# A mixture-of-experts layer whose results are added to the output in memory instead of in a last pass

### Which function is being tuned?

```python
def _L0_ffn_ref(x, norm_w, router_w, gate_w, up_w, down_w):
    residual = x
    xf = _rms_norm(x, norm_w).reshape(-1, D)
    probs = softmax(xf @ router_w.T)
    _, top_idx = top_k(probs, 2)
    sel = one_hot(top_idx, N_EXPERTS).sum(axis=1)
    comb_w = probs * sel
    g = einsum('td,efd->tef', xf, gate_w)
    u = einsum('td,efd->tef', xf, up_w)
    h = silu(g) * u * comb_w[:, :, None]
    y = einsum('tef,edf->td', h, down_w)
    return y.reshape(B, S, D) + residual

h = concat([patch_embed(x), txt], axis=1)
h = h + attn(layernorm(h), ...)          # attn itself adds its input
h = h + _L0_ffn_ref(layernorm(h), ...)
```

### What does the change do?

The output in memory gets 128 spare rows ahead of it. In the attention loop SyncE stores the residual rows to the output as they are ready, and zeros to the spare rows. The softmax is made for each chunk there, its two weights travel in the scattered row, and the reciprocal square root is made with Ln and Exp on ScalarE. In the slot loop the results are multiplied with the weights where they leave PSUM; GpSimd's indirect store adds them to the output rows, and waits for the store before it. The last pass is taken out.

```diff
             def std2(c):
-                nc.scalar.activation(sq[:, 0, 0:nt(c)], v, ACT.Sqrt, bias=cst[:, C_EPS:C_EPS + 1])
-                nc.scalar.activation(sq[:, 1, 0:nt(c)], v, ACT.Sqrt, scale=1.0 + RMS_EPS,
-                                     bias=cst[:, C_EPS + 1:C_EPS + 2]).then_inc(s_sd2, 1)
+                nc.scalar.activation(sq[:, 0, 0:nt(c)], v, ACT.Ln, bias=cst[:, C_EPS:C_EPS + 1])
+                nc.scalar.activation(sq[:, 1, 0:nt(c)], v, ACT.Ln, scale=1.0 + RMS_EPS,
+                                     bias=cst[:, C_EPS + 1:C_EPS + 2]).then_inc(s_ln2, 1)
+                act.wait_ge(s_ln2, c + 1)
+                nc.scalar.activation(rs[:, c, :, 0:nt(c)], sq[:, :, 0:nt(c)], ACT.Exp, scale=-0.5).then_inc(s_sd2, 1)
+
+            def softmax_exp(c):
+                act.wait_ge(s_ex, c + 1)
+                nc.scalar.activation(te[:, 0:nt(c), :], te[:, 0:nt(c), :], ACT.Exp).then_inc(s_exp, 1)
...
+            def residual_out(c):
+                sp.wait_ge(s_upd, min(TILES, 4 * c + 4))
+                for q in range(TQ):
+                    sp.dma_start(out_q[q][:, 4 * c:4 * c + nt(c), :], hres3[32 * q:32 * q + 32, 4 * c:4 * c + nt(c), :]
+                                 ).then_inc(s_base, 16)
...
             def scale2(c):
-                st.link(v.reciprocal(rs[:, c, :, 0:n], sq[:, :, 0:n]))
                 st.mark(v.tensor_scalar(a2[:, c, 0:n], rs[:, c, 0, 0:n], 1.0, None, ALU.add))
                 v.scalar_tensor_tensor(out=bb[:, c, :, 0:n], ...).then_inc(s_s2, 1)
+                st.link(v.tensor_tensor(te[:, 0:n, :], top8[:, 0:n, :], top8[:, 0:n, 0:1].to_broadcast([P, n, 8]), ALU.subtract))
+                v.tensor_tensor(te[:, 0:n, :], te[:, 0:n, :], rs[:, c, 1, 0:n].unsqueeze(2).to_broadcast([P, n, 8]),
+                                ALU.mult).then_inc(s_ex, 1)
                 v.wait_ge(s_s2, c + 1)
+
+            def weights(c):
+                n, x = nt(c), c % XBUF
+                v.wait_ge(s_exp, c + 1)
+                st.link(v.tensor_reduce(esum[:, 0:n], te[:, 0:n, :], AX.X, ALU.add))
+                st.mark(v.reciprocal(esum[:, 0:n], esum[:, 0:n]))
+                st.link(v.tensor_tensor(te[:, 0:n, 2], te[:, 0:n, 1], te[:, 0:n, 0], ALU.subtract))
+                if c >= XBUF:
+                    for j in range(n):
+                        v.wait_ge(s_scat[x][j], scattered(c))
+                st.mark(v.tensor_tensor(xfd[x][:, 0:n, D + 1], te[:, 0:n, 2], esum[:, 0:n], ALU.mult))
+                v.tensor_tensor(xfd[x][:, 0:n, D + 2], te[:, 0:n, 0], esum[:, 0:n], ALU.mult).then_inc(s_wt, 1)
+                st.wait()
...
                 residual(c)
                 sums(c)
+                if c:
+                    weights(c - 1)
                 picks(c)
...
             def scatter(c):
                 pool.wait_ge(s_pos, c + 1)
                 for j in range(nt(c)):
                     pool.wait_ge(s_xf, 4 * c + j + 1)
+                    if j == 0:
+                        pool.wait_ge(s_wt, c + 1)
...
             def store(k, b):
                 pool.wait_ge(s_y, k + 1)
-                pool.tensor_copy(dnow[b][:], dest[:, bass.ds(k, 1)]).then_inc(s_dnow, 1)
+                pool.tensor_copy(dnow[b][:], slotw[:, bass.ds(2 * k + 1, 1)]).then_inc(s_dnow, 1)
+                if not isinstance(k, int) or k:
+                    pool.wait_ge(s_ys[1 - b], 8 * (k + b))
                 pool.wait_ge(s_dnow, k + 1)
                 pool.nop(nofuse=True)
-                pool.indirect_dma_start(ydram, bass.IndirectOffsetOnAxis(ap=dnow[b][:], axis=0),
-                                        ysb[b][:], None).then_inc(s_ys[b], 16)
+                pool.indirect_dma_start(out, bass.IndirectOffsetOnAxis(ap=dnow[b][:], axis=0),
+                                        ysb[b][:], None, compute_op=ALU.add).then_inc(s_ys[b], 16)
...
+            pool.wait_ge(s_pad, 16)
+            pool.wait_ge(s_base, 16 * TQ * CHUNKS)
...
-                    v.scalar_tensor_tensor(out=dest[:, bass.ds(k + 2, 1)], in0=xs[b][:, 2 * P:2 * P + 1],
+                    v.scalar_tensor_tensor(out=pickw[b][:, 0:1], in0=xs[b][:, 2 * P:2 * P + 1],
                                            scalar=slotf[:, 0, bass.ds(k + 2, 1)],
-                                           in1=xs[b][:, 2 * P + 1 + b:2 * P + 2 + b],
-                                           op0=ALU.not_equal, op1=ALU.add).then_inc(s_dest, 1)
+                                           in1=xs[b][:, 2 * P + 1:2 * P + 2],
+                                           op0=ALU.not_equal, op1=ALU.mult).then_inc(s_pickw, 1)
+                    v.wait_ge(s_pickw, k + 3)
+                    v.tensor_tensor(slotw[:, bass.ds(2 * k + 4, 2)], pickw[b][:], xs[b][:, 2 * P + 2:2 * P + 4],
+                                    ALU.add).then_inc(s_slotw, 1)
...
-                    nc.scalar.copy(ylo[o][:], bank[6 + o][:, D:2 * D]).then_inc(s_ylo, 1)
+                    act.wait_ge(s_slotw, k)
+                    nc.scalar.activation(ylo[o][:], bank[6 + o][:, D:2 * D], ACT.Copy,
+                                         scale=slotw[:, bass.ds(2 * k - 2, 1)]).then_inc(s_ylo, 1)
...
-                    v.tensor_tensor(ysb[o][:], bank[6 + o][:, 0:D], ylo[o][:], ALU.add).then_inc(s_y, 1)
+                    v.scalar_tensor_tensor(out=ysb[o][:], in0=bank[6 + o][:, 0:D], scalar=slotw[:, bass.ds(2 * k - 2, 1)],
+                                           in1=ylo[o][:], op0=ALU.mult, op1=ALU.add).then_inc(s_y, 1)
...
-            v.wait_ge(s_upd, TILES)
-            for n in range(TILES):
-                if n % GROUP == 0:
-                    v.wait_ge(s_yg[n // GROUP], 16)
-                if n % 2 == 0:
-                    pair = range(n, min(n + 2, TILES))
-                    for k in range(2):
-                        for a in pair:
-                            t, y = hres[:, D * a:D * (a + 1)], yall[:, 2 * D * a + D * k:2 * D * a + D * k + D]
-                            ins = v.scalar_tensor_tensor(out=t, in0=y, scalar=wts[:, 2 * a + k:2 * a + k + 1], in1=t,
-                                                         op0=ALU.mult, op1=ALU.add)
```

More of the change, by code:

```diff
@@ L57 @@
 C_PAD = C_DEST + TILES
-C_EPS = C_PAD + 2
+C_EPS = C_PAD + 1
 C_SEL = C_EPS + 2
@@ L66 @@
 EARLY = (0, 1, 2, 5, 6)
-DROW = D + 3
+DROW = D + 4
 TOKENS = B * SEQ
-GROUP = 4
+PADR = P
 XC = D + NE
@@ L178, in build @@
         ylo = [at(f"ylo{i}", [P, D], F32, r_ffn + 17920 + 768 * i) for i in range(2)]
-        yall = at("yall", [P, TILES * 2 * D], F32, r_w)
         r_fix = top[0]
@@ L188, in build @@
         cti = sb("cti", [P, 2, NE], I32)
-        wts = sb("wts", [P, TILES * 2])
-        esum = sb("esum", [P, TILES])
-        dest = sb("dest", [P, SLOTS], U32)
+        slotw = sb("slotw", [P, 2 * TAB])
+        pickw = [sb(f"pickw{i}", [P, 2]) for i in range(2)]
         assert top[0] <= r_gh + 6144
@@ L228, in build @@
         z = sb("z", [P, 4, NE])
-        top8 = sb("top8", [P, CHUNKS * 4 * 8])
+        top8 = sb("top8", [P, 4, 8])
+        te = sb("te", [P, 4, 8])
+        esum = sb("esum", [P, 4])
         i8 = sb("i8", [P, 4, 8], U32)
@@ L243, in build @@
         dnow = [sb(f"dnow{i}", [P, 1], U32) for i in range(2)]
-        xs = [sb(f"xs{i}", [P, 2 * P + 3]) for i in range(2)]
+        xs = [sb(f"xs{i}", [P, 2 * P + 4]) for i in range(2)]
         disp = nc.dram_tensor("disp", [(NE + 1) * REGION, DROW], F32, kind="Internal").ap()
-        ydram = nc.dram_tensor("ydram", [2 * TOKENS + 4 * P, D], F32, kind="Internal").ap()
         bank = [ctx.enter_context(nc.psum_tensor(f"bank{i}", [P, 512], F32)) for i in range(5)]
@@ L297, in build @@
         s_ylo = sem("down_low_out")
[L298 to L303, removed]
+        s_ex, s_exp, s_wt, s_ln2 = (sem(n) for n in ("softmax_in", "softmax_exp", "weights_ready", "log_var2"))
+        s_pickw, s_slotw, s_dnow = (sem(n) for n in ("second_weight", "slot_weights", "result_rows_copied"))
+        s_base, s_pad = sem("residual_stored"), sem("pad_rows_stored")
+        out_q = out[PADR:PADR + TOKENS, :].rearrange("(b n q) d -> q b n d", b=B, q=TQ)
         hres3 = hres.rearrange("p (n d) -> p n d", d=D)
@@ L342, in unit, with rest_turn @@
             return None if k < 0 else (k // 3, k % 3)
+        def rest_turn(r):
+            n = DOWN_UNITS + 3 * (r // 2) + r % 2 + 1
+            return next(t for t in range(TURNS) if n in turn_units(t))
         def turn_units(t):
             return range(t * UNITS // TURNS, (t + 1) * UNITS // TURNS)
[L348 to L361, removed]
         @block.sync
@@ L388, in _ @@
             sp.wait_ge(s_kv, 4 * NH)
+            def residual_out(c):
[3 more added lines that the diff above has]
+                                 ).then_inc(s_base, 16)
+            stored = 0
+            sp.dma_start(out[0:PADR, :], zrow[:, 0:D]).then_inc(s_pad, 16)
             for r in range(2 * NE):
+                while stored + 2 < rest_turn(r) // 2:
+                    residual_out(stored)
```

(67 more changed lines are left out.)

### What did one profiled run look like?

One profiled execution on the slowest core, in us unless ns is written; L12 is line 12 of the kernel. 1 busy time (PEld: TensorE's weight loads), 2 busy tenths in 40 slices (PEclk: granted clock), 3 DMA queues, 4 the chain that ended last, 5 costly groups with the idle time before them and its releaser, 6 DMA issues.

```text
span 644.0 us, 12710 instructions
## 1 busy us (share of the span) xinstructions
PE 505.4 (78%) x3128; PEld 471.5 (73%) x3129; DVE 367.1 (57%) x1254; ACT 283.3 (44%) x702; POOL 185.1 (29%) x270
## 2 busy tenths in 40 slices
PE   5998779999758767710699999999999999998000
PEld 2798679877637656610699999999999999998000
DVE  3545547328836656564355555666565556655297
ACT  0264583537636455550344444444444444444100
POOL 0000000002664544572033333333333333334100
PEclk9998899769988897765799999999999999999555
DMA  8972021810222222222222222222222222221795
GB/s 359 429 319 98 2 98 48 296 38 14 76 87 64 87 74 74 76 93 81 56 73 72 72 72 72 72 78 76 75 72 72 72 72 73 73 82 42 255 370 139
DMA packets 55579, 71.62 MB, mean 111 GB/s; under 512 B 18961, under 2 KB 50258, under 8 KB 54018
## 3 DMA queue, kind: packets, MB, share of 16 engines
q1 hardware_dynamic: 41408, 48.12, 23.5%
q0 software_dynamic: 8208, 16.95, 7.4%
q10 hardware_dynamic: 5938, 6.26, 2.9%
HBM read 49.43 MB, written 21.86 MB: 111 GB/s over the span
## 4 chain that ended last, share of the span: by engine, by line
PE 56%; DVE 16%; another core or an unknown queue 8%; ACT 7%; DMA 5%; issue 4%; SPq 2%; ACTq 1%; POOL 0%; DVEq 0%; POOLq 0%
PE bank L917 5%; PE bank L920 5%; PE bank L921 5%; PE bank L919 5%; PE bank L918 5%; PE bank L928 4%; DVE hres L1310 4%; PE bank L937 4%; PE pair L937 4%; DMA band<-in_bands 4%; PE pair L906 3%; PE pair L822 3%; ACT sqjunk L447 3%; PE bank L698 2%
## 5 line engine op out<-in xcount | busy, mean ns | idle before, releaser
L654 POOL DMA_INDIRECT disp<-xf,posu x82 | 79.9, 975 | 213.5 <-ACT xf L557 186.7
L666 POOL DMA_INDIRECT ydram<-ysb,dnow x89 | 87.3, 981 | 69.4 <-POOL dnow L663 66.4
L1275 DVE TENSOR_TENSOR hh<-sg,bank 128x384 f32<-128x384 f32 x89 | 49.3, 554 | 94.1 <-ACT sg L614 94.1
L614 ACT ACTIVATE sg<-bank 128x384 f32<-128x384 f32 x89 | 43.7, 491 | 112.4 <-PE bank L921 112.4
L698 PE MATMUL bank<-wcT,imgT 128*128 128x193 f32 x432 | 76.1, 337 | 11.4 <-DVE tmp L1015 10.7
L698 PEld LDWEIGHTS bank<-wcT,imgT 128*128 128x128 f32 x432 | 73.8, 196 | 13.3 <-DVE tmp L1015 9.2
L917 PE MATMUL bank<-wa,xh 128*128 x178 | 67.9, 381 | 0.0
L920 PE MATMUL bank<-wa,xh 128*128 x178 | 60.4, 339 | 0.0
L919 PE MATMUL bank<-wa,xl 128*128 x178 | 60.4, 339 | 0.0
L921 PE MATMUL bank<-wa,xl 128*128 x178 | 60.3, 339 | 0.0
L918 PE MATMUL bank<-wa,xh 128*128 x178 | 59.9, 336 | 0.0
(11 more groups left out here) (228 smaller groups left out, 1099.7 us busy)
## 6 DMA issues: line engine op xcount, KB each, us to landing
xs<-disp SPq DMA_DIRECT2D x89, 96.0 KB, 1.9
imgT<-in_pixels SPq DMA_DIRECT2D x4, 1536.0 KB, 18.6
band<-in_bands SPq DMA_DIRECT2D x4, 1536.0 KB, 12.9
yall<-ydram SPq DMA_DIRECT2D x5, 768.0 KB, 13.5
yall<-ydram ACTq DMA_DIRECT2D x5, 768.0 KB, 14.6
hres<-in_text SPq DMA_DIRECT2D x1, 3072.0 KB, 34.4
wa<-in_gate_up_w SPq DMA_DIRECT2D x8, 384.0 KB, 8.7
ring<-in_gate_up_w SPq DMA_DIRECT2D x32, 96.0 KB
```

Source lines behind the costliest of these rows:

```text
L654: pool.indirect_dma_start(disp, bass.IndirectOffsetOnAxis(ap=posu[c % XBUF][:, 2 * j + k:2 * j + k + 1], axis=0), xfd[c % XBUF][:, j, :], None
L666: pool.indirect_dma_start(ydram, bass.IndirectOffsetOnAxis(ap=dnow[b][:], axis=0), ysb[b][:], None).then_inc(s_ys[b], 16)
```

### What were the times without the change?

| what | us |
|---|---|
| median of 3 executions | 641.68 |
| lowest, highest | 638.17, 648.16 |
| profiled execution: its time, its span | 645.72, 644.0 |
| TensorE busy in the span | 505.4 |
| VectorE, ScalarE, GpSimd busy | 367.1, 283.3, 185.1 |
| stretch 340 to 592 (slot loop): TensorE busy of 252 | 251.44 |
| stretch 160 to 322 (attention loop): TensorE, VectorE, GpSimd busy of 162 | 95.75, 91.49, 77.33 |
| stretch 604 to 644 (tail): TensorE, VectorE busy of 40 | 0.00, 30.12 |

### Did it help?

The kernel now needs 17.0% more time.

The changed kernel takes 750.92 us (median of 10 executions, 747.49 to 752.53); the kernel before, timed beside it, takes 643.34 us (637.83 to 650.26). The ratio is 1.170, with a 95% interval of 1.166 to 1.174. The profiled execution has a span of 751.9 us, against 644.0 before.

A forecast was written before the change was run, and what follows sets the result against it. The slot loop, paced by TensorE at 3.12 us, was to be paced by GpSimd's store chain at 3.65 us. Sum: 641.7 - 44 (tail) + 47 (slot loop) + 13 (attention loop) = 658 us, range 607 to 710.

The forecast's parts named there:

- GpSimd's chain: Slot loop: one store at a time makes a second clock, 3.65 us per slot against TensorE's 3.12, 47 us more.
- From landing to issue: Slot loop: at least 0.30 us from a store's landing to the next issue, read between issues with nothing to wait for.
- The add: Slot loop: reading the destination in memory and adding lengthens each store by an estimated 0.7 us; no row priced it.
- The other side: Slot loop: added read overlaps, landing stays near 2.6 us, TensorE paces, time 611 us; faster by over 2% given 0.33.
- The tail: After the last result store lands: result reloads, softmax, 41 tiles of weighted adds and stores fall away, about 44 us less.
- The attention loop: About seven more small VectorE operations per chunk, 18 us at most, and two short ScalarE activations; counted as 13 us more.

### Why was the prediction wrong?

**The cause, as measured.** A slot's result is now added to the output in memory, and each such store waits until the one before has landed. One landing of an adding store takes 3.8 us and the way from the landing to the next issue 0.8 us, 4.6 us for a slot, where TensorE needs 3.1. Over 88 steps the loop grew by 131.7 us. The stretch ahead of the first store costs 14.7 us more and the lost tail gives 38.5 back, which makes the 107.9 us by which the profiled span grew. It takes both: with the wait and a plain store the kernel took 625.8 us, with the add and two stores in flight (to two outputs in turn) 622.1 us, with neither 619.5 us, and with both 750.9 us. A plain store alone in flight lands in 2.3 us, so its chain of 2.3 + 0.8 us just fits under TensorE's step; the add makes the same chain 1.5 us longer, and from there every tenth of a microsecond is paid 88 times.

**The mechanism was named, its two terms were too small.** The prediction set GpSimd's chain against TensorE's step, as the longer of two, and gave the chain 2.6 us of landing, 0.7 for the add and 0.30 from the landing to the next issue: 3.65 us as it summed them, or 47 us over the loop. Measured are 3.8 and 0.8 us, 4.61 us a slot, and 131.7 us. The two terms share what was missing about evenly, half a microsecond each.

- *From landing to issue, 0.30 instead of 0.8 us.* The 0.30 us was read between two scatters of the attention loop that had nothing to wait for. But the trace of the kernel before had a row for a store that does wait. There the result store, which waited only for the copy of its row numbers, started 0.76 us after the end of that copy; 87 such waits took 66.4 us in all. The price of a step behind a wait has to be read from a step behind a wait. This is half a microsecond a slot, 44 us in the loop. How much of the 0.8 us is the wait itself, and how much the instructions between it and the issue, was not separated. The row of GpSimd's timeline before, with the idle time ahead of the store in brackets, and the sum of these times from the store's own line (us, times):

```profile
452.04 0.98 POOL L666 DMA_INDIRECT ydram<-ysb,dnow  x1 [0.76 <-POOL dnow L663]
```

```profile
  POOL dnow L663: 66.4, 87
```

- *The add, 0.7 instead of 1.5 us.* A plain store alone in flight landed in 2.3 us, an adding one in 3.8. Of the 1.5 us, GpSimd's own issue is 0.59 (1.565 us against 0.976), which no row of the kernel before shows and the prediction did not think of; the other 0.9 lies between the recorded end of the issue and the landing, where an adding store makes 96 packets more on its DMA queue, as the pages of the changed kernel and of the one with the plain store show (16752 against 8208 packets in all). How far the longer issue itself delays the landing was not tried. Against the landing of 2.6 us on which the prediction built, which was that of two stores overlapping, the excess is 1.2 us, half a microsecond more than the 0.7 assumed.

**The other side was named with the wrong condition.** It was said that the time ends near 611 us if the added read hides and the landing stays at 2.6 us. With a landing of 2.6 us and the measured 0.8 us to the next issue a step would be 3.4 us, over TensorE's 3.1, so that landing was not short enough. With a plain store under the same wait the landing was 2.3 us, and the time 625.8 us. The other way is a second store in flight: with two adding stores in flight, on separate outputs, the issue was still 1.564 us long and the time 622.1 us. What the change keeps apart with its wait is two adds to the same rows. The Trainium skill, "DMA: Bandwidth & Descriptors", section "Rules for kernel authors", says that an accumulating DMA reads its destination and writes it later with nothing held in between, and that one must wait for the earlier DMA's semaphore. No run here shows a lost add; that the wait is needed was not tried, only its price.

**The tail was right to within 6 us.** About 44 us were to fall away; the time from the last result store to the end fell from 46.8 to 8.3 us, 38.5 us. The prediction let the kernel end with the last landing, but from the start of the last store to the end of the span 8.3 us remain, of which the landing takes 3.5 to 4.0; in the variants of the changed kernel that were run it is 8.3 to 10.4 us.

**The attention loop came out near its size by luck.** The prediction counted 13 us for some seven small VectorE instructions per chunk; the first result store came 14.7 us later. But the loop itself grew by 8.6 us, and with Ln replaced by Identity, all those VectorE instructions still there, it was as short as before (145.7 us, 146.0 before). What cost the 8.6 us are ScalarE's table loads, 22 of 1.28 us, two in each chunk, because Ln and Exp alternate; without Ln one is left, as in the kernel before. The prediction left them out. VectorE had room there, with 91.49 us busy of 162 in the kernel before. The rest of the 14.7 us was there before the loop began (4.2 us) or came behind it (1.9 us). These parts are not shown to come from the change: in three further kernels with the same attention loop it began between 0.4 us earlier and 5.8 us later than before, and the first store came 8.4 to 12.5 us later than before. The Trainium skill, "ScalarE: Activation LUTs", section "Table sets: the hidden batching unit", says that one set holds both functions, so that ln and then exp need one load. This trace disagrees, with one load ahead of the Ln pair and one ahead of the Exp behind it in each of the 11 chunks, 22 in all; the measurement decides.

### What carries over to other kernels?

A chain that is made to wait for itself runs beside the loop as a second clock, and the slower of the two is paid on every turn: add up landing, wake and issue, each from a row in which the step does wait, and ask how far that is from the loop's own step. Here, beside a loop step of 3.1 us, a chain of 2.3 + 0.8 us cost 6.4 us over the 88 turns and one of 3.8 + 0.8 us 128.8 us, each against the same store with two in flight. When a last pass is taken out by adding in memory, look first for a form that keeps two stores in flight on rows that can't meet, as the kernel did that added to two outputs in turn, at 622.1 us (its two halves would still have to be summed, which was not priced).

### What did the runs show of the hardware?

- An indirect store of 128 rows of 768 bytes that adds in memory takes GpSimd 1.565 us to issue and lands 3.8 us after the start of the issue; the same store without the add takes 0.976 us and lands after 2.3 us alone in flight, after 2.6 to 2.8 us with two.
- From a landing to the start of the next indirect store that waits for it some 0.8 us pass, with or without the add; between two indirect scatters with nothing to wait for it is 0.30 us.
- While an adding store's issue is recorded as running, GpSimd's next small copy is recorded beside it and takes 0.78 us instead of 0.20; it lies ahead of the wait and costs nothing here.
